# Last expert layer of a four-layer token model on one core: the first four slot tiles read after 13 of 19 scatters, experts 0 to 5 of the tile list from an early numbering, tile buffers in another region

## The chip, the core and the metric

The kernel runs on one core of a Trainium2 chip. The metric is device time in microseconds (us) of one execution; the time given is the median of three. TensorE (PE) does the matmuls, VectorE (DVE) and ScalarE (ACT) the elementwise work, GpSimd (POOL) issues the indirect transfers, SyncE (SP) the plain ones.

## The reference, cut to what matters

64 images of 37 tokens (36 patches and a class token), 2368 tokens of 256 features, go through a patch embedding, a state-space block, a mixture of experts, an attention block over the 37 tokens of an image, and a last mixture of experts. Each part adds to a residual `h` behind a layer norm. The change is in the last mixture, in which each token goes to one expert:

```
tokens = layernorm(h).reshape(-1, 256)                  # 2368 tokens
probs = softmax(tokens @ Wr + br)                       # 8 experts
expert = argmax(probs); max_prob = probs[expert]
y = relu(tokens @ W1[expert] + b1[expert]) @ W2[expert] + b2[expert]   # 256 -> 512 -> 256
out = h + y * max_prob
```

## The kernel before, in words

**Work of the last layer.** The 2368 tokens are cut into TT = 19 row tiles of 128 (the last has 64). Tokens are sorted by expert through memory: every token gets a slot number, its row (`h`, the normed vector, gate and token number; ROW = 514 words) is scattered to that row of the buffer `slots`, and then `slots` is read in ST = 26 slot tiles of 128 rows, each of which belongs to one expert. A slot tile is two matmuls against that expert's weights, which lie in SBUF, between transposes, and an indirect scatter of 128 rows to the output.

**Two halves of the numbering.** The router's logits of the first EARLY = 13 row tiles are there before the last of the eight chunks of attention is through. So the numbering is made in two parts, PARTS. In `dve_last`, `choose(0)`, `weigh(0)`, `count_of(0)`, `full_tiles()` and `number(0, ...)` number the tokens of row tiles 0 to 12: for each expert as many rows as fill whole slot tiles go to the front of the list (`full_end`, a running sum over the experts, says where each expert's full tiles end), the rest behind. Then come the last chunk's layer norm (`dve_center`, `dve_fold`, `dve_scale`; lines 453, 468, 474), then `choose(1)`, `weigh(1)`, `count_of(1)`, `other_tiles()` and `number(1, ...)` for row tiles 13 to 18. `find_owners` (line 2361 on) works out the expert of each of the 26 slot tiles into `expert_i` and raises `tiles_ready`.

**Rows to slots.** For each row tile t: PE turns `h` and the normed vector (`turn_rows`, lines 1515 and 1518), ACT copies 512 columns to `token_row[t % 8]` (`copy_rows`, line 1860), DVE writes gate and token number beside it (`tag`, lines 2328 and 2329), and POOL issues the indirect scatter (line 1099) when slot number, copy and tag are there. Its landing raises `rows_out[t % 8 // 2]`, which also guards the reuse of the eight row buffers. `tag(11)` to `tag(14)` stand behind `number(1, ...)` in DVE's order. A wait on these counters is exact only where no later transfer of the same counter can be in flight.

**Slots to tiles.** SP waits for all 19 scatters (line 984), loads slot tiles 0 to 3 (`load_rows`, line 990) into four buffers `slot_row`, and each later tile s + 4 once tile s is done with its buffer (`y_ready`, line 989). PE waits for all row copies, `tiles_ready` and the weights (lines 1609 to 1611), then turns the first tile (`turn_x`, line 1554) and goes on with `hidden` (line 1565), `turn_x` of the next tile, `outputs` of the tile before (line 1581) and `turn_hidden` (line 1573). DVE adds biases (lines 2415, 2424) and makes the output row (line 2430), ACT copies between (lines 1890, 1896, 1901), POOL scatters the output rows (line 1106). PE reads the expert of tile s from `expert_i` ahead of `hidden`.

**Buffers.** `token_row` and `slot_row` both begin at word 0 of `area`, so that no load of a slot tile may start before the scatters that read `token_row` are through. `gflat` is a region that is free after attention; before the change the scratch of `find_owners` (`spare`, `spare2`) lies in it.

Of the kernel before, what the change touches and what calls it, by code (L numbers as in the profile page):

```python
# [12 lines left out]
P = 128  # L13
# [4 lines left out]
CH = IC * L  # L18
NCH = NI // IC
D, HALVES = 256, 2  # L20
# [22 lines left out]
TT = 19  # L43
TP = TT * P
E8 = 8
# [8 lines left out]
HID1 = 512  # L54
ST = T // P + E8
assert ST % 4 == 2 and ST * P >= (T + E8 * (P - 1)) // P * P
ROW = 2 * D + 2
NR = 8
EARLY = 13
PARTS = ((0, EARLY), (EARLY, TT))  # L60
NOBODY = 1 << 30

F32, BF16, I32 = mybir.dt.float32, mybir.dt.bfloat16, mybir.dt.int32
# [41 lines left out]
def build(nc, small, dense, patches, w_lin, a_rows, up0, dn0, w1, w2, b1, b2, gates_dram, slots,  # L105
          rows_dram, delta_dram, late_rows, late_delta, h_dram, gate_dram, out):
    with ExitStack() as ctx:
# [3 lines left out]
        def sem(name):  # L111
            return ctx.enter_context(nc.semaphore(name))
# [46 lines left out]
        def carve(words, dt=F32):  # L159
            v = area[:, a_off[0]:a_off[0] + words]  # L160
            a_off[0] += words
            assert a_off[0] <= AREA, a_off[0]
            return v if dt == F32 else v.bitcast(dt)
# [81 lines left out]
        a_off[0] = 0  # L245

        token_row = [area[:, n * ROW:(n + 1) * ROW] for n in range(NR)]
        slot_row = [carve(ROW) for _ in range(4)]
        slot_xT = [carve(D).rearrange("p (k n) -> p k n", k=2) for _ in range(2)]
        hid_rT = [carve(HID1).rearrange("p (k n) -> p k n", k=4) for _ in range(2)]  # L250
        out_row = [carve(D) for _ in range(2)]
        assert max(a_off[0], NR * ROW) <= w_off
        a_off[0] = w_off + 2 * 32 * D
        b1r = carve(E8 * HID1)
        b2r = carve(E8 * D)
# [13 lines left out]
            home(18640 + n * E8, E8) for n in range(7)]  # L269
        bounds = home(18696, 3 * E8)  # L270
        full_tile = home(18720, E8 * TT).rearrange("p (e t) -> p e t", e=E8)
        spare = gflat[:, TT * 128:TT * 128 + 3 * ST * E8]
        spare2 = gflat[:, TT * 128 + 3 * ST * E8:TT * 128 + 3 * ST * E8 + ST]

        ps = ctx.enter_context(nc.psum_tensor("ps", [P, 8, 512], F32))

# [55 lines left out]
        MOE["moe1"] = {n: sem(f"moe1_{n}") for n in ("logits", "logits_copied", "logits_turned")}  # L332
        lg1, exp1 = sem("moe1_lg"), sem("moe1_exp")
        chosen, counted, slot_ready = sem("chosen"), sem("counted"), sem("slot_ready")
        tiles_ready = sem("tiles_ready")
        empty_set, empty_out, bias_in = sem("empty_set"), sem("empty_out"), sem("bias_in")
        token_set = sem("token_set")
        rows_ps, rows_copied, rows_tagged = sem("rows_ps"), sem("rows_copied"), sem("rows_tagged")
        rows_out = [sem(f"rows_out{n}") for n in range(NR // 2)]
        slots_in = [sem(f"slots_in{n}") for n in range(4)]  # L340
        x_turned, x_copied = sem("x_turned"), sem("x_copied")
        hid_ps, hid_biased, hid_relu = sem("hid_ps"), sem("hid_biased"), sem("hid_relu")
# [44 lines left out]
        def quarter(i, u):  # L387

            return i + (u + 2) // 4

        def slot_tiles(eng, step):

# [407 lines left out]
        def _(sp):  # L800
# [180 lines left out]
            sp.wait_ge(MOE["moe1"]["logits_turned"], 2)  # L981
            sp.dma_start(b2r, b2.partition_broadcast(P)).then_inc(bias_in, 16)
            for n in range(NR // 2):
                sp.wait_ge(rows_out[n], 16 * (len(range(2 * n, TT, NR)) + len(range(2 * n + 1, TT, NR))))

            def load_rows(i, u, first=False):
                s, j, r = tile(i, u)
# [3 lines left out]

            for u in range(-2, 2):
                load_rows(0, u, first=True)
            with sp.Fori(1, ST // 4) as i:
                for u in range(-2, 2):
                    load_rows(i, u)
# [5 lines left out]
        def _(pool):  # L1002
# [91 lines left out]
            for t in range(TT):  # L1094
                n = min(P, T - t * P)
                pool.wait_ge(slot_ready, 1 if t < EARLY else 2)
                pool.wait_ge(rows_tagged, t + 1)
                pool.wait_ge(rows_copied, t + 1)
                nc.gpsimd.indirect_dma_start(
                    out=slots, out_offset=bass.IndirectOffsetOnAxis(ap=slot_i[0:n, t:t + 1], axis=0),  # L1100
                    in_=token_row[t % NR][0:n, :], in_offset=None).then_inc(rows_out[t % NR // 2], 16)

            for s in range(ST):
                j = s % 2
# [11 lines left out]
        def _(pe):  # L1116
# [441 lines left out]
            def expert_of(s):  # L1558
                return pe.value_load(expert_i[0:1, ds(s, 1)], min_val=0, max_val=E8 - 1)
# [28 lines left out]
            def pe_tile(i, u, last=False):  # L1588
                s, j, r = tile(i, u)
                first = isinstance(i, int) and i == 0 and u == -2  # L1590

                alone = first or u == 0
                e = expert_of(s) if alone else loaded["this"]
                if not first:
                    before = expert_of(s - 1) if alone else loaded["before"]
                hidden(s, j, e)
                if not last:
                    turn_x(i, u + 1)
                if not first:
                    outputs(s - 1, 1 - j, before)  # L1600
                if u not in (-1, 3):
                    loaded["this"], loaded["before"] = expert_of(s + 1), e
                turn_hidden(s, j)


# [1 line left out]
            pe.sem_inc(hid_turned, 2)  # L1607
            pe.sem_inc(y_ps, 2)
            pe.wait_ge(rows_copied, TT)
            pe.wait_ge(tiles_ready, 1)  # L1610
            pe.wait_ge(ffn1_in, 32)
            turn_x(0, -2)
            slot_tiles(pe, pe_tile)
# [304 lines left out]
        def _(dve):  # L1918
# [427 lines left out]
            def other_tiles():  # L2346
# [9 lines left out]
                link(nc.vector.tensor_tensor(over_step, over_end, over, ALU.subtract))  # L2356
                link(nc.vector.tensor_tensor(over_step, over_step, S("e_over"), ALU.add))

            def find_owners():

                link(nc.vector.tensor_scalar(bounds[:, E8:2 * E8], S("e_next"), all_full, None, ALU.add))
                link(nc.vector.tensor_scalar(bounds[:, 2 * E8:3 * E8], over_end, bounds[:, 2 * E8 - 1:2 * E8], None,
                                             ALU.add))
                owner = spare.rearrange("p (s e) -> p s e", s=ST)
                link(nc.vector.tensor_tensor(owner, bc(S("slot_tile"), 2, 3 * E8), bc(bounds, 1, ST), ALU.is_ge))
                link(nc.vector.tensor_tensor(owner, owner, bc(S("owner_w"), 1, ST), ALU.mult))
                link(nc.vector.tensor_reduce(spare2, owner, AX, ALU.add))
                link(nc.vector.tensor_scalar(spare2, spare2, float(E8 - 1), None, ALU.min))
                nc.vector.tensor_copy(expert_i[:], spare2).then_inc(tiles_ready, 1)

            def dve_last():
                dve_scale(dve, ln, NCH - 2, 0)
                choose(0)
                weigh(0)
                dve.wait_ge(token_set, 1)
                for t in range(NR):
                    tag(t)
                add_projected(NCH - 1)
                count_of(0)
                full_tiles()  # L2380
                number(0, full_rows, first_row, step_row)
                dve_center(dve, ln, NCH - 1, 7)
                dve_fold(dve, ln, NCH - 1, 1)
                dve_scale(dve, ln, NCH - 1, 1)
                link(nc.vector.tensor_scalar(full_rows, full_rows, float(P), None, ALU.add))
                link(nc.vector.tensor_tensor(first_row, first_row, step_row, ALU.add))
                tag(NR)
                choose(1)
                tag(NR + 1)
                weigh(1)  # L2390
                tag(NR + 2)
                count_of(1)
                other_tiles()
                number(1, full_rows, first_row, over_step)
                for t in range(NR + 3, 2 * NR - 1):
                    tag(t)
                find_owners()
                for t in range(2 * NR - 1, TT):
                    tag(t)
# [152 lines left out]
```

## Time and profile before

| what | value |
|---|---|
| timed runs | 1063.68, 1064.86, 1068.71 us; median 1064.86 |
| span of the profiled execution, first to last instruction | 1058.0 us |
| the median less that span, taken as what lies around it | 6.9 us |
| PE, DVE, ACT, POOL busy in the span | 86%, 63%, 47%, 28% |
| mean granted clock of PE | 0.933 |
| PE's first instruction of the slot tiles | at 927.34 us |
| the profiled execution's end | 1058.0 us |

The profiled execution has no time of its own beside its span; the last line of the table's time part is therefore the difference of a median and a span. In every row below times are microseconds from the start of the span, durations of single instructions in the list by lines are ns, and L1565 is line 1565 of the kernel before. "x4" is four instructions merged into one row. A bracket gives the engine's idle time before the row and what ended it. A granted clock of 0.50 is 1.2 GHz, 1.00 is 2.4 GHz.

### The profile page before, as it was taken

How to read it: one execution, taken by the hardware profiler on the slowest of the kernel's cores; microseconds unless marked ns; L12 is line 12 of the kernel's file. 1: busy time of each engine (PE TensorE's matmuls, PEld its weight loads, DVE VectorE, ACT ScalarE, POOL GpSimd, SP SyncE). 2: the span in 40 equal slices, each digit the busy share in tenths (PEclk: the TensorE clock that was granted, in tenths of full speed). 3: DMA queues.
4: the chain of work that ended last, by engine and by line, in shares of the span. 5: the costliest groups of instructions: out<-in, count | busy, mean ns of one | idle time of the engine just before them, and what ended most of it. 6: DMA issues, size and time to landing. Idle time of an engine off the chain costs nothing.

```text
span 1058.0 us, 17620 instructions
## 1 busy us (share of the span) xinstructions
PE 908.9 (86%) x5865; PEld 585.8 (55%) x5866; DVE 667.1 (63%) x1146; ACT 500.9 (47%) x946; POOL 292.9 (28%) x357
## 2 busy tenths in 40 slices
PE   7997487778787776888999999899999997589996
PEld 6773443333333331546777777667676674356664
DVE  2543887899999999544555445367777786423332
ACT  1226677888988983243222222334544433223332
POOL 4932712224333440000000000164444431512122
PEclk9999759999999999899999999979999998579999
DMA  6273579554222115633112210000000002523230
GB/s 247 100 260 125 197 250 264 161 141 101 58 56 58 39 38 227 288 160 95 47 48 60 64 59 0 0 2 1 1 2 0 1 2 109 196 78 93 64 89 29
DMA packets 96401, 100.67 MB, mean 95 GB/s; under 512 B 64334, under 2 KB 81615, under 8 KB 94672
## 3 DMA queue, kind: packets, MB, share of 16 engines
q1 hardware_dynamic: 93600, 92.52, 27.7%
q0 software_dynamic: 2736, 7.30, 1.9%
q8 instruction: 39, 0.64, 0.3%
q14 instruction: 26, 0.21, 0.1%
HBM read 73.12 MB, written 39.18 MB: 106 GB/s over the span
## 4 chain that ended last, share of the span: by engine, by line
PE 59%; DVE 15%; issue 12%; ACT 6%; DMA 4%; SPq 3%; POOL 0%; ACTq 0%; another core or an unknown queue 0%; DVEq 0%; POOLq 0%
PE ps L567 9%; PE ps L629 8%; DVE mem L2099 6%; PE ps L1565 5%; PE ps L1130 5%; PE ps L1581 4%; PE ps L1460 3%; PE ps L1394 3%; PE ps L1249 2%; DVE mem L2083 2%; SPq L909 2%; PE ps L1406 2%; ACT mem L1706 2%; PE ps L1416 1%; PE ps L1209 1%
## 5 line engine op out<-in xcount | busy, mean ns | idle before, releaser
L1087 POOL TENSOR_TENSOR mem<-mem 128x296 f32<-128x296 f32 x128 | 86.9, 714 | 353.9 <-ACT mem L1801 313.6
L1706 ACT ACTIVATE mem<-ps 128x512 f32<-128x512 f32 x288 | 155.2, 615 | 25.9 <-PE ps L1209 17.1
L1064 POOL TENSOR_SCALAR mem<-mem,sm 128x16 f32<-128x16 f32 x148 | 104.6, 729 | 178.1 <-PE ps L1249 178.1
L567 PE MATMUL ps<-mem 128*128 (+1 forms) x384 | 110.2, 416 | 0.6 <-DVE mem L540 0.6
L1209 PEld LDWEIGHTS ps<-mem 64*128 64x128 bf16 x1140 | 62.9, 99 | 84.6 <-ACT mem L1706 64.1
L1216 PE MATMUL ps<-mem 64*128 64x512 bf16 x296 | 65.3, 405 | 50.0 <-DVE mem L2099 22.6
L629 PE MATMUL ps<-mem 128*128 128x296 f32 x352 | 100.7, 416 | 2.6 <-DVE mem L693 2.6
L653 ACT ACTIVATE mem<-ps 128x296 f32<-128x296 f32 x88 | 36.8, 418 | 136.9 <-PE ps L567 136.9
L1209 PE MATMUL ps<-mem 64*128 64x128 bf16 x1140 | 92.8, 230 | 6.5 <-ACT mem L1706 6.2
L2083 DVE TENSOR_TENSOR mem<-mem 128x1024 f32<-128x1024 f32 x72 | 87.9, 1220 | 15.0 <-ACT mem L1706 15.0
L1249 PE MATMUL ps<-mem 128*32 128x512 f32 x592 | 86.6, 658 | 7.8 <-issue 3.1
L2088 DVE TENSOR_TENSOR ps<-mem 128x1024 f32<-128x1024 f32 x72 | 88.3, 1226 | 6.4 <-ACT mem L1731 6.1
L1731 ACT ACTIVATE mem<-ps 128x1024 f32<-128x1024 f32 x74 | 75.7, 1023 | 27.7 <-PE ps L1216 27.0
L2099 DVE TENSOR_TENSOR mem<-mem,ps 128x1024 f32<-128x1024 f32 x72 | 87.2, 1211 | 2.1 <-PE ps L1216 2.1
L567 PEld LDWEIGHTS ps<-mem 128*128 128x128 f32 x384 | 73.2, 191 | 25.1 <-issue 2.1
L629 PEld LDWEIGHTS ps<-mem 128*128 128x128 f32 x352 | 67.0, 191 | 24.7 <-DVE mem L693 4.0
L693 DVE TENSOR_TENSOR mem<-mem 128x296 f32<-128x296 f32 x88 | 41.1, 467 | 36.5 <-ACT mem L653 34.4
L1216 PEld LDWEIGHTS ps<-mem 64*128 64x128 bf16 x296 | 17.3, 95 | 77.0 <-DVE ps L2088 39.6
L687 DVE TENSOR_TENSOR mem<-mem 128x296 f32<-128x296 f32 x64 | 29.9, 466 | 47.1 <-ACT mem L653 41.1
L1565 PE MATMUL ps<-mem 128*128 x104 | 52.4, 628 | 7.5 <-issue 6.9
L474 DVE TENSOR_TENSOR mem<-mem 128x592 f32<-128x592 f32 (+1 forms) x32 | 25.8, 806 | 46.6 <-ACT mem L447 46.6
L1130 PE MATMUL ps<-mem 128*128 128x288 f32 x192 | 50.5, 416 | 5.4 <-DMA mem<-in_patches 5.4
(259 smaller groups left out, 1581.1 us busy)
## 6 DMA issues: line engine op xcount, KB each, us to landing
mem<-gates SPq DMA_DIRECT2D x7, 1184.0 KB, 6.1
mem<-in_w SPq DMA_DIRECT2D x2, 4096.0 KB, 16.2
slots<-mem SPq DMA_DIRECT2D x1, 6682.0 KB, 23.6
mem<-slots SPq DMA_DIRECT2D x26, 257.0 KB, 2.7
mem<-in_patches SPq DMA_DIRECT2D x7, 864.0 KB, 4.6
mem<-factor_rows SPq DMA_DIRECT2D x296, 16.0 KB, 1.8
mem<-factor_rows SPq DMA_DIRECT2D x37, 128.0 KB, 2.3
mem<-delta_rows SPq DMA_DIRECT2D x9, 512.0 KB, 4.5
```

The costliest lines, as they stand in the source:

```text
L567: mm = nc.tensor.matmul(ps[:, bank, 0:CH], w[:, k, row0:row0 + P], xn[:, k, cols], start=(k == 0), stop=(k == HALVES - 1))
L629: mm = nc.tensor.matmul(ps[:, 1 + 2 * cj + m, 0:CH], dn_w[:, j - 2, m * P:(m + 1) * P], hid2[:, b, :], start=(j == 2 and n == nt), stop=(j ...
L1064: nc.gpsimd.tensor_scalar(c_win4[:, t % WINS * 2 + r, :, w0:w0 + 8].rearrange("p j (x i) -> p j x i", i=2)[:, :, :, i], c_all[:, r * 16:r ...
L1087: last = nc.gpsimd.tensor_tensor(kbd[p % 2][:, a, im, :, :], bc(kT[cj][:, a, t0:t0 + L], 1, 8), bc(mask, 2, L), ALU.mult)
L1130: mm = nc.tensor.matmul(ps[:, 2 * j + m, 0:IC * NP], wl[:, f, m * P:(m + 1) * P], xin[:, j, f, :], start=(f == 0), stop=(f == FK - 1))
L1209: mm = nc.tensor.matmul(ps[:, ring_bank(at_), e * BT:(e + 1) * BT], a_stat[64 * r:64 * r + 64, g, e, :], delta_in[b % 2][64 * r:64 * r + 6 ...
L1249: mm = nc.tensor.matmul(ps[32 * j:32 * j + 32, Y_BANK, :], c_win[:, win:win + 32], state(t, quad // 2)[:, quad % 2 * 512:quad % 2 * 512 + ...
L1565: mm = nc.tensor.matmul(ps[:, 2 + j, 0:HID1], slot_xT[j][:, k, :], w1s[:, k, ds(e * HID1, HID1)], start=(k == 0), stop=(k == 1))
L1706: nc.scalar.activation(decay_slots[b % 2][:, :, 4 * k:4 * k + 4], ps[:, ring_bank(at_), :].rearrange("p (e t) -> p t e", e=4), ACT.Exp).th ...
L2083: nc.vector.tensor_tensor(state(t, m), decay_of(t, m), state(t - 1, m), ALU.mult).then_inc(multed, 1)
L2088: nc.vector.tensor_tensor(ps[:, GROW_BANK:GROW_BANK + 2, :].rearrange("p b n -> p (b n)"), decay_of(t, m), state(t - 1, m), ALU.mult).then ...
L2099: nc.vector.tensor_tensor(now, now, ps[:, INJ_BANK:INJ_BANK + 2, :], ALU.add).then_inc(added, 1)
```

## The change

SP waits for the scatters of row tiles 0 to 12 alone, loads slot tiles 0 to 3, and then waits for the rest, before the load of tile 4. The scatter of row tile 13 raises a counter of its own, `row13_out`, since it would else be in flight on the counter of tiles 4, 5 and 12. DVE gets three more instructions behind `number(0, ...)`, `find_first_owners`, which find the experts of slot tiles 0 to FIRST_FULL - 1 = 5: 13 x 128 tokens over 8 experts leave at most 8 x 127 over, so that at least 648 rows, which is more than five tiles, lie in full tiles, and the first six tiles are full ones. `find_owners` writes the other 20. PE starts on `rows_copied`, `slot_ready` and `first_tiles`, and waits for `tiles_ready` within tile 5. The buffers of the slot tiles move to `gflat`, the scratch of the owners to the end of the region ahead of the weights.

```diff
 EARLY = 13
 PARTS = ((0, EARLY), (EARLY, TT))
+FIRST_FULL = -(-(EARLY * P - E8 * (P - 1)) // P)
...
-        slot_row = [carve(ROW) for _ in range(4)]
-        slot_xT = [carve(D).rearrange("p (k n) -> p k n", k=2) for _ in range(2)]
-        hid_rT = [carve(HID1).rearrange("p (k n) -> p k n", k=4) for _ in range(2)]
-        out_row = [carve(D) for _ in range(2)]
+        slot_row = [gflat[:, n * ROW:(n + 1) * ROW] for n in range(4)]
+        slot_xT = [gflat[:, 4 * ROW + n * D:4 * ROW + (n + 1) * D].rearrange("p (k n) -> p k n", k=2)
+                   for n in range(2)]
+        hid_rT = [gflat[:, 4 * ROW + 2 * D + n * HID1:4 * ROW + 2 * D + (n + 1) * HID1].rearrange(
+            "p (k n) -> p k n", k=4) for n in range(2)]
+        out_row = [gflat[:, 4 * ROW + 2 * D + 2 * HID1 + n * D:4 * ROW + 2 * D + 2 * HID1 + (n + 1) * D]
+                   for n in range(2)]
...
-        spare = gflat[:, TT * 128:TT * 128 + 3 * ST * E8]
-        spare2 = gflat[:, TT * 128 + 3 * ST * E8:TT * 128 + 3 * ST * E8 + ST]
+        spare = area[:, w_off - 3 * ST * E8 - ST:w_off - ST]
+        spare2 = area[:, w_off - ST:w_off]
...
+        def rows_scattered(n, end):
+
+            return 16 * len([t for t in range(end) if t % NR // 2 == n and t != EARLY])
...
             for n in range(NR // 2):
-                sp.wait_ge(rows_out[n], 16 * (len(range(2 * n, TT, NR)) + len(range(2 * n + 1, TT, NR))))
+                sp.wait_ge(rows_out[n], rows_scattered(n, EARLY))
...
             for u in range(-2, 2):
                 load_rows(0, u, first=True)
+            assert 4 < FIRST_FULL == 6
+            for n in range(NR // 2):
+                sp.wait_ge(rows_out[n], rows_scattered(n, TT))
+            sp.wait_ge(row13_out, 16)
...
-                    in_=token_row[t % NR][0:n, :], in_offset=None).then_inc(rows_out[t % NR // 2], 16)
+                    in_=token_row[t % NR][0:n, :], in_offset=None).then_inc(
+                        row13_out if t == EARLY else rows_out[t % NR // 2], 16)
...
+                if isinstance(i, int) and i == 0 and u == 3:
+                    pe.wait_ge(tiles_ready, 1)
                 turn_hidden(s, j)
...
             pe.wait_ge(rows_copied, TT)
-            pe.wait_ge(tiles_ready, 1)
+            pe.wait_ge(slot_ready, 2)
+            pe.wait_ge(first_tiles, 1)
             pe.wait_ge(ffn1_in, 32)
...
+            def find_first_owners():
+
+                owner = spare.rearrange("p (s e) -> p s e", s=ST)[:, 0:FIRST_FULL, 0:E8 - 1]
+                link(nc.vector.tensor_tensor(owner, bc(S("slot_tile")[:, 0:FIRST_FULL], 2, E8 - 1),
+                                             bc(bounds[:, 0:E8 - 1], 1, FIRST_FULL), ALU.is_ge))
+                link(nc.vector.tensor_reduce(spare2[:, 0:FIRST_FULL], owner, AX, ALU.add))
+                nc.vector.tensor_copy(expert_i[:, 0:FIRST_FULL], spare2[:, 0:FIRST_FULL]).then_inc(first_tiles, 1)
...
-                nc.vector.tensor_copy(expert_i[:], spare2).then_inc(tiles_ready, 1)
+                nc.vector.tensor_copy(expert_i[:, FIRST_FULL:ST], spare2[:, FIRST_FULL:ST]).then_inc(tiles_ready, 1)
...
                 number(0, full_rows, first_row, step_row)
+                find_first_owners()
                 dve_center(dve, ln, NCH - 1, 7)
```

`link` makes DVE's next instruction wait for the end of this one.

## Rows read from the trace of the kernel before

**Rows 1.** Who waited for whom, PE: us in total, times, longest

```profile
PE ps L1554 <- DMA mem<-slots: 13.0, 1, 13.0
```

**Rows 2.** Chain that ended last, 904 to 928 us: start, us, what

```profile
912.65 3.08 DMA slots<-mem,slot_i
...
921.79 2.60 DMA slots<-mem,slot_i
...
924.46 2.64 DMA mem<-slots
...
927.34 0.68 PE ps L1554 x2
```

**Rows 3.** The same chain over one slot tile, 943 to 949 us

```profile
945.29 1.72 PE ps L1565 x4
947.01 0.22 PE ps L1554 x2
947.23 1.73 PE ps L1581 x8
948.95 0.44 PE ps L1573 x4
```

**Rows 4.** Timeline of POOL, row tiles 1, 11, 12 and 18, and the first output scatter

```profile
895.42 0.96 POOL L1099 DMA_INDIRECT slots<-mem,slot_i  x1 [0.30 <-issue]
...
912.65 0.96 POOL L1099 DMA_INDIRECT slots<-mem,slot_i  x1 [2.25 <-DVE mem L2329]
913.91 1.25 POOL L1099 DMA_INDIRECT slots<-mem,slot_i  x1 [0.30 <-ACT mem L1860]
...
921.79 0.90 POOL L1099 DMA_INDIRECT slots<-mem,slot_i  x1 [0.30 <-issue]
941.68 1.00 POOL L1106 DMA_INDIRECT out_h<-mem,slot_token  x1 [18.98 <-DVE mem L2430]
```

**Rows 5.** Timeline of DVE and ACT, end of the first numbering and the last chunk's norm

```profile
892.81 0.17 DVE L2322 CAST slot_i<-slot_f 128x13 int32<-128x13 f32 x1
892.89 0.76 DVE L453 TENSOR_TENSOR mem<-mem,ps 128x592 f32<-128x592 f32 x1
893.69 0.70 ACT L437 ACTIVATE mem<-mem 128x592 f32<-128x592 f32 x1 [1.17 <-DVE mem L453]
...
898.54 0.15 DVE L2328 COPY mem<-gate 128x1 f32<-128x1 f32 x1 [0.71 <-DMA slots<-mem,slot_i]
```

**Rows 6.** Timeline of DVE and ACT, 902 to 916 us

```profile
902.23 0.20 DVE L2278 TENSOR_REDUCE mem<-mem 128x6 f32<-128x48 f32 x1
902.46 0.21 DVE L2279 TENSOR_TENSOR mem<-mem 128x48 f32<-128x48 f32 x1
...
915.42 0.18 DVE L2369 CAST expert_i<-mem 128x26 int32<-128x26 f32 x1
...
915.81 0.59 ACT L1860 ACTIVATE mem<-ps 64x512 f32<-64x512 f32 x1 [1.59 <-DMA slots<-mem,slot_i]
```

**Rows 7.** Line 990, the loads of slot tiles: time from issue to landing

```profile
DMA to landing us min/median/max: 2.5/2.7/3.4
```

**Rows 8.** PE by stretches of 0.8 us: length, busy (x), granted clock, DMA share, GB/s

```profile
895.60:896.40 0.80, 0.54 (x5) 0.75 0.85 329
...
912.40:913.20 0.80, 0.80 (x5) 0.58 0.00 0
...
914.00:914.80 0.80, 0.32 (x3) 1.00 0.81 314
...
916.40:917.20 0.80, 0.00 (x0) 0.55 0.32 118
...
936.40:937.20 0.80, 0.80 (x2) 0.65 0.00 0
```

**Rows 9.** Chain over the first slot tile, 928 us on

```profile
928.58 3.79 PE ps L1565 x4
```

More of the change, by code:

```diff
@@ L247, in build @@
         token_row = [area[:, n * ROW:(n + 1) * ROW] for n in range(NR)]
-        slot_row = [carve(ROW) for _ in range(4)]
-        slot_xT = [carve(D).rearrange("p (k n) -> p k n", k=2) for _ in range(2)]
-        hid_rT = [carve(HID1).rearrange("p (k n) -> p k n", k=4) for _ in range(2)]
-        out_row = [carve(D) for _ in range(2)]
-        assert max(a_off[0], NR * ROW) <= w_off
+        slot_row = [gflat[:, n * ROW:(n + 1) * ROW] for n in range(4)]
[5 more added lines that the diff above has]
+                   for n in range(2)]
+        assert 4 * ROW + 4 * D + 2 * HID1 <= 2 * E8 * CH and NR * ROW <= w_off - 3 * ST * E8 - ST
         a_off[0] = w_off + 2 * 32 * D
@@ L334, in build @@
         chosen, counted, slot_ready = sem("chosen"), sem("counted"), sem("slot_ready")
-        tiles_ready = sem("tiles_ready")
+        tiles_ready, first_tiles = sem("tiles_ready"), sem("first_tiles")
         empty_set, empty_out, bias_in = sem("empty_set"), sem("empty_out"), sem("bias_in")
@@ L339, in build @@
         rows_out = [sem(f"rows_out{n}") for n in range(NR // 2)]
+        row13_out = sem("row13_out")
         slots_in = [sem(f"slots_in{n}") for n in range(4)]
```

## The prediction

> **What bounds the kernel now.** I read the chain of waits first, at its end: from 927 us on it is PE alone, tile after tile. One slot tile in the steady state is 1.72 + 0.22 + 1.73 + 0.44 = 4.11 us [rows 3], and 26 of them fill the time to the end. So whatever moves PE's first slot tile moves the end by as much, unless the tiles themselves change. Next I read who waited for whom on PE: its longest single wait of this stage is 13.0 us, for the first load of a slot tile [rows 1]. The chain backward from there is a line of transfers [rows 2]: the scatter of row tile 18 is issued at 921.79 and has landed 2.60 us later, SP issues the first load at 924.46, that lands after 2.64 us, and 0.24 us later, at 927.34, PE turns the first tile. POOL issues the scatters one by one, 1.26 us apart where nothing holds it, so what lies between row tile 12 and row tile 18 is POOL's issue time [rows 4]. That PE is 86% busy over the whole span says nothing here: in this stretch it is idle.
>
> **The change, part by part.**
>
> *The wait shortened from 19 scatters to 13.* I need the moment at which the scatter of row tile 12 has landed; no row shows it, so I take it from its neighbours. It is issued at 913.91 and its issue takes 1.25 us, 0.29 more than the others [rows 4]. Two landings within the stream can be read. Row tile 11, issued at 912.65, landed after 3.08 us [rows 2]; row tile 1, issued at 895.42, released DVE's tag of row tile 8 at 898.54 [rows 4, 5], 3.1 us. The last of all took 2.60 us, with nothing behind it [rows 2]. Row tile 12 has six scatters behind it, so I take 3.08 + 0.29 = 3.37 us, which gives 917.28; the ends are 2.60 us (916.51) and 3.37 us.
>
> *Three DVE instructions put on the chain.* They stand between the cast that ends the first numbering and the centering of the last chunk, which follows it without a gap and which ACT waits for [rows 5]. From there the last chunk's norm, its logits, the second numbering and the tag of row tile 11 follow in turn, and POOL sat 2.25 us idle for that tag [rows 4]. So their whole length delays scatters 11 and 12. The compare has 6 x 7 outputs and the reduce 6; the nearest rows are a 128x48 operation of 0.21 and a reduce of the same of 0.20 us, the reduce 0.23 from its start to the next, the other then about 0.25 [rows 6]. The cast costs what the next instruction waits, 0.08 us, as the cast of the slot numbers did (892.81 to 892.89) [rows 5]. 0.25 + 0.23 + 0.08 = 0.56 us; the bounds are 0.3, the two at the fixed part of such an instruction, and 0.8, with a full cast of 0.18 [rows 6] and its link. Scatter 12 has then landed at 917.84, and SP issues 0.07 later, at 917.91.
>
> *The first load.* Before, 2.64 us with nothing else moving [rows 2]; the loads ranged from 2.5 to 3.4, median 2.7 [rows 7]. It now runs beside six scatters. While scatters are issued the DMA engines are between 0.32 busy at 118 GB/s and 0.85 at 329 [rows 8], so there is room, but not the whole. A scatter in the stream took 3.08 where the last took 2.60, 0.48 more; I add about that, 3.1 us, with 2.64 and 3.4 plus one issue distance of 1.26, 4.7, as the ends. Landing 921.0, PE 0.24 later, at 921.25. The page DMA: Bandwidth & Descriptors of the Trainium skill, section "Queues, rings and completion order", says that a transfer's increment of its semaphore is a strongly ordered write, behind every earlier write of that DMA engine, in whatever queue. By it the load would be reported only after the writes of the scatters begun before it, and the sum would be nearer to 1060.2 than to what I forecast; no row here has a load beside scatters, so I leave it to the second rival.
>
> *What hides the rest.* PE's other conditions: the row copies end at 915.81 + 0.59, so at about 917.0 with the delay, released by scatter 11 [rows 6]; `slot_ready` and `first_tiles` are earlier; all come before 921. `find_owners` is unchanged in size and ends at about 916.2 (915.42 + 0.18 + 0.56 [rows 6]), and PE needs it only in tile 5, more than 20 us later. Its cover is thus large. The load of tile 4 waits for all scatters, which land at 924.4 + 0.6, and for the first finished tile. POOL's first output scatter, at 941.68 before [rows 4], comes to about 935.6. Ten microseconds lie between, so that wait should cost nothing; without that cover it would stop PE at tile 4 for what the last scatter is late. SP's added waits are passed before. The buffers in another region change neither sizes nor engines: nothing, from about 0.3 us either way at the row of a load. The counter of row tile 13 adds no instruction.
>
> **The sum.** PE's first slot tile moves from 927.34 to 921.25, 6.1 us. The bounds of the terms alone are 3.7 (load 4.7 us, DVE 0.8, landing as taken) and 7.6 (landing at 916.51, DVE 0.3, load 2.64).
>
> *PE's clock.* It was granted 0.50 up to 912.9, rose, and fell back at 916.5, 2.2 us after PE's last matmul at 914.3 [rows 8]. PE now stands idle from about 914.9 to 921.25, still over 6 us, so it should again begin at 1.2 GHz. Before, it rose at 936.7, that is 9.4 us after the restart [rows 8]. Each microsecond of matmul at 1.2 GHz gives back half: four `hidden` matmuls took 3.79 us against 1.72 [rows 9, 3]. I carry the 9.4 us over unchanged in the main term, but I let it vary by 3 us, so 1.5 us of time. The page TensorE: Matmul & The Clock Gate, section "Part 1: The HAM clock gate", says that the moment of the rise differs from run to run of the same kernel. By it the sum could come out a microsecond or two to either side in one run; the 5 us spread of the three timed runs does not contradict it and does not show it either. As before was rather late against the first dense stretch of matmuls (928.58 on [rows 9]), I add 0.2 us of gain, and take 6.3 us. So the span goes from 1058.0 to 1051.7 us, and with the 6.9 us around it the time to 1058.6, against the median 1064.86.
>
> **The rivals.** What a measurement of this kernel can tell from no change is about 0.5%, 5.3 us, so the forecast is near that edge (1059.5).
>
> *The clock rises sooner.* PE restarts after a pause half as long, with the same work. For it: the matmuls from 928.58 on were dense for 3.8 us without a rise [rows 9]. Against: nothing ties it to the pause. If it comes 4 us sooner, 2 us more are gained: 1056.6.
>
> *The load pays for the traffic.* The first load, and the later landings in its wake, run beside scatters that move up to 329 GB/s [rows 8]. One more issue distance, 1.26, for the load, and as much again for scatter 12, whose issue of 1.25 us instead of 0.96 shows that POOL can be held up in this stretch [rows 4]: 1058.6 + 2.5 = 1061.1. The rule on ordered writes above would work this way too. For it: 3.08 against 2.60 for a scatter in the stream [rows 2]. Against: the free share of the engines.
>
> *It doesn't do what it says.* If scatters were reported only when the stream ends, the first loads would start where they do now, and the three DVE instructions would be left: 1064.86 + 0.6 = 1065.4. Against: the landings of row tiles 1 and 11 released DVE and ACT while later ones were in flight [rows 5, 6].
>
> *Slower: PE stays at 1.2 GHz in the first tiles.* The start falls at another moment, in a stage with pauses between matmuls, and the clock doesn't rise after two tiles. A tile then costs about 4.1 us more. It decides from 1.5 tiles on (6.3 / 4.1); from 2.8 tiles on it is slower by over 0.5%. For it: the granted clock fell at about 896 and rose only at about 912.9, though PE was mostly busy in between [rows 8]. Against: the order of work after the restart is the same as the one that brought the rise in 9.4 us. With four tiles more: 1058.6 + 16.4 = 1075.0.
>
> **How the numbers follow.** Forecast 0.57, clock sooner 0.20, load pays 0.15, no earlier start 0.05, clock stays low 0.03. The forecast's own range is 1057.3 to 1060.0; about 0.05 of its 0.57 lies beyond 1059.5. Faster by over 0.5%: 0.52 + 0.20 = 0.72. Within: 0.05 + 0.15 + 0.05 = 0.25. Slower: 0.03. The range goes down to the clock rival with a little beyond it, 1055.2, and up past the traffic rival to 1062.4; outside are the last two cases and the tails, under 0.2.
>
> **What would show it.** In the changed profile: three DVE instructions of 0.56 us ahead of L453's centering; SP's first load at 917.9; PE's wait for the first load about 6.5 us instead of 13.0; the first slot tile at 921.2; a steady tile of 4.11 us as now; no wait of PE for a load at tile 4; 0.50 as the clock at the restart and a rise some 9 us later. Wrong would make it: the first load issued after 920 (landing or DVE delay mis-sized), over 3.7 us to its landing (traffic), or a low clock over more than three tiles.

## The result, and the profile after

The median of nine runs is 1056.1 us (1050.72 to 1064.03), against 1063.68 us (1059.29 to 1068.71) for nine runs of the kernel before: a ratio of 0.9928, 95% interval 0.9902 to 0.9954, 7.6 us between the medians. The forecast was 1058.6.

The profiled execution of the changed kernel is its longest run: it took 1064.03 us with a span of 1062.2, 4 us more than the span of before. Single runs of one kernel lie 9 to 13 us apart, so that two spans can't be laid side by side. What can be compared is the stage of the change. Its mark is the cast that ends the first numbering, just ahead of where the kernels begin to differ on DVE: line 2322 at 892.81 before [rows 5], line 2339 at 904.78 after. From the mark to the end it was 165.19 us before and is 157.42 after, 7.8 us less, in line with the timed runs. All "stage times" below are counted from that mark. The lines of the changed kernel differ in number: 1554 is now 1568, 1565 is 1579, 1860 is 1877.

First the timeline of DVE and ACT at the mark (columns as in the rows of before):

```profile
904.78 0.17 DVE L2339 CAST slot_i<-slot_f 128x13 int32<-128x13 f32 x1
904.86 0.20 DVE L2379 TENSOR_TENSOR mem<-mem 128x42 f32<-128x42 f32 x1
905.10 0.20 DVE L2381 TENSOR_REDUCE mem<-mem 128x6 f32<-128x42 f32 x1
905.33 0.17 DVE L2382 CAST expert_i<-mem 128x6 int32<-128x6 f32 x1
905.40 0.76 DVE L462 TENSOR_TENSOR mem<-mem,ps 128x592 f32<-128x592 f32 x1
906.20 0.70 ACT L446 ACTIVATE mem<-mem 128x592 f32<-128x592 f32 x1 [1.72 <-DVE mem L462]
```

Between the cast and the centering stand the three new instructions, 0.62 us instead of 0.08 [rows 5], and ACT waits for the centering as before. Now POOL's scatters of row tiles 11, 12 and 18, from its timeline:

```profile
923.94 0.96 POOL L1112 DMA_INDIRECT slots<-mem,slot_i  x1 [2.53 <-ACT mem L1877]
925.20 1.25 POOL L1112 DMA_INDIRECT slots<-mem,slot_i  x1 [0.30 <-issue]
...
933.10 0.90 POOL L1112 DMA_INDIRECT slots<-mem,slot_i  x1 [0.30 <-issue]
```

and the chain that ended last, over the same stretch:

```profile
925.20 3.78 DMA slots<-mem,slot_i
...
929.12 3.25 DMA mem<-slots
932.38 0.25 issue
932.62 0.67 PE ps L1568 x2
...
933.32 0.39 ACT mem L1907
933.71 0.23 issue
933.94 3.79 PE ps L1579 x4
```

The reader is to see that the chain leaves the scatters at row tile 12, not 18 [rows 2]: the scatter issued at 925.20 lands at 928.98, SP issues the first load at 929.12, and PE's first tile begins at 932.62, before the scatter of row tile 18 has even been issued. PE's wait for the first load has gone from 13.0 us [rows 1] to 6.1 (who waited for whom, PE):

```profile
PE ps L1568 <- DMA mem<-slots: 6.1, 1, 6.1
```

PE's clock, by stretches (length, PE busy, granted clock, DMA share, GB/s):

```profile
914.30:918.00 3.70, 2.42 (x22) 0.96 0.89 204
918.00:921.30 3.30, 3.20 (x15) 0.50 0.88 332
921.30:928.20 6.90, 2.95 (x21) 0.99 0.51 192
928.20:932.60 4.40, 0.00 (x0) 0.50 0.86 209
932.60:938.20 5.60, 4.87 (x8) 0.50 0.73 282
938.20:945.60 7.40, 5.51 (x24) 0.99 0.00 0
```

PE restarts at 1.2 GHz as before, but the clock rises sooner. The last stretch has a granted clock of 0.99, so that its first 0.15 us were still low: the rise is at 938.36, 5.7 us after the restart. Read in the same way, the 0.65 of the stretch from 936.40 to 937.20 [rows 8] puts the rise of before at 936.96, 9.6 us after the restart (the prediction read 9.4). The clock also was at 2.4 GHz for part of the numbering.

One wait stands in the trace of before and in no other of this document. Ahead of the second count of tokens DVE sat idle for 1.45 us, and the profile names no engine of this core for it. First the line of before, then the same operation after:

```profile
906.70 0.21 DVE L2304 TENSOR_SCALAR mem<-ps 128x48 f32<-128x48 f32 x1 [1.45 <-remote]
...
917.93 0.20 DVE L2321 TENSOR_SCALAR mem<-ps 128x48 f32<-128x48 f32 x1
```

In stage time this operation begins at 13.89 before and at 13.15 after. Only one execution of before was profiled, so it is not known whether its timed runs have the wait too. If they don't, 1.45 of the 7.8 us of stage time are not the change's.

### The profile page after: what moved, and what is told of

The parts are those of the page before. It is cut to its first block, busy times and chain, and to the rows that moved or that the text cites. A ratio compares the mean times of both kernels' runs of the same rounds, so it can differ in the third digit from the quotient of the medians.

```text
span 1062.2 us, 17626 instructions
## 1 busy us (share of the span) xinstructions
PE 918.6 (86%) x5865; PEld 591.1 (56%) x5866; DVE 667.5 (63%) x1149; ACT 500.8 (47%) x946; POOL 296.5 (28%) x357
## 4 chain that ended last, share of the span: by engine, by line
PE 63%; DVE 15%; issue 11%; ACT 7%; DMA 2%; SPq 1%; ACTq 0%; POOL 0%; DVEq 0%; POOLq 0%
PE ps L576 9%; PE ps L638 8%; DVE mem L2116 5%; PE ps L1144 5%; PE ps L1579 5%; PE ps L1595 4%; PE ps L1263 3%; PE ps L1474 3%; PE ps L1408 3%; PE ps L1223 2%; PE ps L1274 2%; PE ps L1420 2%; DVE mem L2100 2%; ACT mem L1723 2%; PE ps L1230 2%
## 5 line engine op out<-in xcount | busy, mean ns | idle before, releaser
L1077 POOL TENSOR_SCALAR mem<-mem,sm 128x16 f32<-128x16 f32 x148 | 107.5, 748 | 186.1 <-PE ps L1263 186.1
L1223 PEld LDWEIGHTS ps<-mem 64*128 64x128 bf16 x1140 | 64.9, 101 | 89.3 <-ACT mem L1723 69.5
L1230 PE MATMUL ps<-mem 64*128 64x512 bf16 x296 | 69.3, 420 | 47.1 <-DVE ps L2105 21.0
L1223 PE MATMUL ps<-mem 64*128 64x128 bf16 x1140 | 95.6, 236 | 7.0 <-ACT mem L1723 6.6
L1230 PEld LDWEIGHTS ps<-mem 64*128 64x128 bf16 x296 | 18.6, 97 | 73.1 <-DVE ps L2105 36.4
```

What stands on the lines that cost most here:

```text
L1077: nc.gpsimd.tensor_scalar(c_win4[:, t % WINS * 2 + r, :, w0:w0 + 8].rearrange("p j (x i) -> p j x i", i=2)[:, :, :, i], c_all[:, r * 16:r ...
L1223: mm = nc.tensor.matmul(ps[:, ring_bank(at_), e * BT:(e + 1) * BT], a_stat[64 * r:64 * r + 64, g, e, :], delta_in[b % 2][64 * r:64 * r + 6 ...
L1230: return nc.tensor.matmul(ps[:, bank, :], b_in[t % INJ][rows, m, :], dx_in[t % INJ][rows, m, :, :].rearrange("p x n -> p (x n)"), start=st ...
```

## The experiments

All were timed in five rounds beside the kernel before. The ratios have intervals of 0.3 to 0.5% to either side, so that they tell a part of 7 us from none, but not a part of 1 us. Steps of that size are read in the profiles, by stage times, from one profile of each kernel; the two of the changed kernel differ by 0.1 to 0.3 us in every column. The table has them in one place: the first `slots` load of SP, PE's first tile, how long after it the clock rose, and the end.

| kernel | first load | first tile | rise after | end | ratio (95%) |
|---|---|---|---|---|---|
| before | 31.65 | 34.53 | 9.6 | 165.19 | 1 |
| changed | 24.34 | 27.84 | 5.7 | 157.42 | 0.9928 (0.9902 to 0.9954) |
| changed, again | 24.25 | 27.67 | 5.6 | 157.13 | 0.9943 (0.9916 to 0.9970) |
| e1 wait for all | 31.20 | 34.11 | 9.8 | 165.20 | 0.9990 (0.9951 to 1.0030) |
| e2 one search | 23.57 | 26.83 | 10.5 | 158.10 | 0.9950 (0.9920 to 0.9981) |
| e3 tags ahead | 22.39 | 26.80 | 10.4 | 158.23 | 0.9938 (0.9913 to 0.9964) |
| e4 five fillers | 24.09 | 27.72 | fell within it | 157.24 | 0.9940 (0.9912 to 0.9968) |
| e5 held scatters | 24.69 | 27.71 | 5.7 | 157.24 | 0.9930 (0.9901 to 0.9959) |
| e6 seven fillers | 23.75 | 27.07 | never fell | 155.04 | 0.9957 (0.9926 to 0.9989) |
| e7 early fillers | 22.10 | 25.68 | 4.3 | 154.94 | 0.9911 (0.9879 to 0.9944) |
| e8 all together | 20.55 | 24.67 | risen | 151.97 | 0.9885 (0.9833 to 0.9937) |
| e9 bias later | 23.89 | 27.39 | 9.9 | 158.65 | 0.9941 (0.9912 to 0.9970) |
| e10 all, bias later | 19.83 | 22.77 | fell within it | 151.79 | 0.9906 (0.9870 to 0.9942) |

**e1: is the gain the shortened wait?**

```diff
             for n in range(NR // 2):
-                sp.wait_ge(rows_out[n], rows_scattered(n, EARLY))
+                sp.wait_ge(rows_out[n], rows_scattered(n, TT))
+            sp.wait_ge(row13_out, 16)
```

(and the later copy of these waits removed)

> The changed kernel, with SP's wait for all 19 scatters put back ahead of the first four loads; first owners, PE's waits and the buffers stay as changed. Theory (the whole gain is the earlier first load): the gain is gone and the three DVE instructions are left, 0.6 us above the kernel before, ratio 1.000 to 1.002; in the trace SP's first load follows the landing of the last scatter and PE waits some 12.5 us for it. Rival (part of the gain is the place of the buffers or PE's lighter wait): ratio 0.998 or below, with the first load still after the last scatter.

```profile
926.46 2.78 DMA slots<-mem,slot_i
929.26 0.04 issue
929.30 2.67 DMA mem<-slots
931.97 0.25 issue
932.21 0.68 PE ps L1566 x2
```

This is the chain of e1, back in the old shape: the last scatter, then the load, then PE. PE waits 12.8 us for it. The ratio is 0.999, its interval holds the 1.000 to 1.002 of the theory and also the rival's 0.998; in stage time e1 ends where before ends, 165.20 against 165.19. That equality is made of two differences: e1's first tile is 0.42 us earlier (it pays 0.54 for the search, and lacks the 1.45 us wait of before), and the time from there to the end is 0.43 longer. So an effect of the buffers' place or of PE's lighter wait of a few tenths is not excluded. Against the changed kernel e1 differs in SP's wait alone, and ends 7.8 us later: 6.3 us of that are the start of the first tile, 1.4 the time from there to the first output scatter (14.4 against 13.0), in which the clock is low for 9.8 instead of 5.7 us. The gain is the wait, and what the clock does after it.

**e2: the price of the early search, and whether it is needed.**

```diff
-                find_first_owners()
...
-                nc.vector.tensor_copy(expert_i[:, FIRST_FULL:ST], spare2[:, FIRST_FULL:ST]).then_inc(tiles_ready, 1)
+                nc.vector.tensor_copy(expert_i[:], spare2).then_inc(tiles_ready, 1)
...
-            pe.wait_ge(slot_ready, 2)
-            pe.wait_ge(first_tiles, 1)
+            pe.wait_ge(tiles_ready, 1)
```

(and PE's wait in tile 5 removed)

> The changed kernel without the early search for owners: find_owners writes all 26 experts, PE waits for tiles_ready ahead of the first tile. Theory (the three DVE instructions lie on the chain, and the full search ends some 5 us before the first load has landed): 0.55 us less than the changed kernel, ratio about 0.992, the centering of the last chunk 0.08 us after the cast of the slot numbers instead of 0.62, PE's first tile still released by the load. Rival (PE needs the early experts): the first tile is released by DVE's find_owners and starts later, ratio 0.993 or above.

In e2's timeline the centering follows the cast after 0.09 us, as before the change:

```profile
901.50 0.17 DVE L2336 CAST slot_i<-slot_f 128x13 int32<-128x13 f32 x1
901.59 0.76 DVE L462 TENSOR_TENSOR mem<-mem,ps 128x592 f32<-128x592 f32 x1
...
928.33 0.66 PE L1568 MATMUL ps<-sm,mem 128*128 128x128 f32 x2 [5.57 <-DMA mem<-slots]
```

PE's first tile is still released by the load. The full search ends at 21.2 us of stage time, 5.6 us before PE's first tile at 26.83, so the early experts are not needed at all. The first tile starts 1.0 us earlier than in the changed kernel, 0.54 of it the search. But the end comes 0.7 us later (158.10), since the clock here rose 10.5 us after the restart (PE by stretches: the numbering, then from the first tile on):

```profile
904.60:918.30 13.70, 11.43 (x48) 0.50 0.75 251
...
928.33:938.80 10.47, 8.67 (x16) 0.50 0.39 153
938.80:944.00 5.20, 4.48 (x19) 0.99 0.08 19
```

The predicted half microsecond was not there to be measured: the ratio is 0.995, the rival's side of 0.993, for a reason that was not the rival's, and its interval holds 0.992 too.

**e3: what scatters 11 and 12 wait for.**

```diff
                 tag(NR + 2)
+                tag(NR + 3)
+                tag(NR + 4)
                 count_of(1)
...
-                for t in range(NR + 3, 2 * NR - 1):
+                for t in range(NR + 5, 2 * NR - 1):
```

> The changed kernel with the tags of row tiles 11 and 12 ahead of the second count instead of behind the second numbering. Theory (scatters 11 and 12 wait for the tags alone, 2.5 us of POOL idle): scatter 11 follows scatter 10 after 1.26 us, scatter 12 another 1.26 later with an issue of 0.96 us, the first load starts some 1.9 us earlier, ratio about 0.991 (2 us less than the changed kernel). Rival (the row copies of ACT hold them next, or the landing isn't set by the issue): POOL waits for ACT instead and the first load moves by under 0.7 us.

Scatters 10, 11 and 12 now follow each other (16.41, 17.68, 18.95) and the issue of 12 takes 0.96 us. The first load starts at 22.39, 1.95 earlier, as expected. The first tile, however, starts only 1.0 earlier:

```profile
919.46 4.17 DMA mem<-slots
923.63 0.24 issue
923.87 0.68 PE ps L1568 x2
```

The first load took 4.17 us beside the other scatters, the longest first load of all. With a rise of the clock after 10.4 us, nothing is left at the end (158.23 against 157.42).

**e5: the other scatters' traffic.**

```diff
                 pool.wait_ge(slot_ready, 1 if t < EARLY else 2)
+                if t == EARLY:
+                    pool.wait_ge(slots_in[0], 16)
```

> The changed kernel with POOL holding the scatter of row tile 13, and so the last six, until the first load has landed, so that the landing of scatter 12 and the first load have nothing beside them. Theory (the traffic of the other scatters costs 0.4 us at the landing of scatter 12 and 0.6 at the first load): scatter 12 lands 2.6 to 3.0 us after its issue instead of 3.8, the first load takes 2.6 to 2.7 instead of 3.25, the first tile starts some 1.4 us earlier; the last six scatters land about 37 us after the cast of the slot numbers, before tile 4's load wants them at about 40, and cost nothing. Rival (both are fixed latencies, slow in this trace by chance): 3.2 us and more for the load, no shift.

```profile
921.05 2.77 DMA mem<-slots
923.82 0.25 issue
924.07 0.67 PE ps L1570 x2
```

Half of the theory holds. With no scatter beside it the first load takes 2.77 us, against 3.25, 3.17, 3.0 and 4.17 in the changed kernel, its repeat, e2 and e3. But scatter 12, issued at 20.44, released SP only at 24.69, 4.25 us later (4.1 without SP's own 0.13), although nothing followed it. So its slow landing is not the traffic behind it. In e3 and e10, where it is issued ahead of the long search on DVE, its issue takes 0.96 instead of 1.25 us and it lands after about 3.3 and 3.15. That the search slows the landing fits these two, but not e8: there scatter 12 also went ahead of the search, with nothing behind it and an issue of 1.03 us, and landed after 3.86. So what makes it slow stays open. The first tile starts only 0.13 us earlier than in the changed kernel, not the 1.4 expected. The last six scatters were issued from 28.2 to 34.6 and cost nothing at tile 4.

**e4 and e6: PE's clock at the restart.**

```diff
                 for t in range(9, TT):
                     turn_rows(t)
+                keep_busy(5)      # 7 in e6
+
+            def keep_busy(n):
+
+                for _ in range(n):
+                    nc.tensor.matmul(ps[:, 5, :], ident, S("turn"), start=True, stop=True)
```

> The changed kernel with five matmuls of ident by a 128x512 constant into an unused PSUM bank behind the last row transpose, whose result nobody reads, to fill PE's wait for the first load. Theory (the 1.2 GHz at the restart follows from the pause): the first tile runs at 2.4 GHz, four hidden matmuls in 1.9 instead of 3.8 us, 2.4 us or more less than the changed kernel, ratio 0.989 to 0.991. If the clock is at 1.2 GHz when they start, they take about 8.5 us and delay the first tile by some 2 us instead. Rival (the clock does not depend on that pause): first tile still at 1.2 GHz, no change against the changed kernel, ratio 0.993.

> As e4 with seven filler matmuls instead of five, so that PE's last pause before the first tile is under 0.5 us instead of 1.8. Theory: the clock then stays at 2.4 GHz into the first tile, the four hidden matmuls take 1.9 us instead of 3.4 to 3.8, and the time from PE's first tile to the first output scatter falls from 12.9 to about 10.5 us; in all 2.4 us less than the changed kernel. Rival (the fall in e4 came of something else): again at 1.2 GHz in the first tile. If the fillers run past the landing, the first tile starts up to 1 us later.

With five fillers 1.8 us of pause were left. The transposes of the first tile ran at 2.4 GHz, then the clock fell and the four hidden matmuls took 3.40 us. With seven the pause was 0.8 us, and the clock stayed up. PE by stretches of e6, around its first tile at 926.23:

```profile
923.00:925.00 2.00, 2.00 (x6) 1.00 0.70 189
925.00:927.00 2.00, 0.83 (x3) 1.00 0.94 245
927.00:929.00 2.00, 1.21 (x3) 1.00 0.85 322
929.00:931.00 2.00, 0.99 (x4) 1.00 0.90 359
```

and in its chain the hidden matmuls of the first tile take 1.99 us instead of 3.79:

```profile
927.79 1.99 PE ps L1585 x4
```

From the first tile to the first output scatter it was 14.3 us before (48.87 - 34.53), 13.0 in the changed kernel, and 11.4 in e6, not the 10.5 expected. From the first tile to the end it was 130.66, 129.58 and 127.97. So by these profiles the low clock at the restart costs 2.7 us in the kernel before and 1.6 in the changed one. The timed runs of e6 (0.9957) don't show this; in them the fillers may have met a low clock, as the expectation of e4 says, but only one run was profiled.

**e7: the pauses in the numbering.** Two fillers ahead of `pe_var(...)` and one behind `turn_rows(6)` in `pe_last`.

> The changed kernel with two filler matmuls ahead of the variance of the last chunk and one behind the turn of row tile 6, where PE waits for DVE and ACT in the numbering. Theory (those pauses make the clock fall 3 us after the cast of the slot numbers, and every matmul up to about 16 us after it runs at 1.2 GHz): the four logits matmuls take 1.2 us instead of 2.6, the second cast comes 1 to 2 us earlier than 18.1 us after the first, and the first load as much earlier. Rival (the chain there is DVE and ACT): the matmuls are faster, but the cast moves by under 0.5 us.

The theory holds, with a size just above its upper end. PE's stretches in e7, from the mark at 896.76:

```profile
896.80:902.00 5.20, 3.32 (x11) 1.00 0.28 102
902.00:907.00 5.00, 3.64 (x23) 1.00 0.70 187
907.00:913.20 6.20, 3.34 (x26) 0.99 1.01 338
```

The clock didn't fall for 16 us. The second cast comes at 16.04 instead of 18.10, the first load at 22.10 instead of 24.34. The timed runs point the same way (median 1053.6, ratio 0.9911), but their interval holds the 0.9928 of the changed kernel too.

**e8, e9 and e10: parts together, and the bias load.**

> One search, tags of 11 and 12 ahead, last six scatters held until the first load has landed, fillers in the numbering (three) and three behind the last row transpose. Theory: the parts add, 0.55 (search) + 1.9 (tags) + 1.0 (traffic) + 1 to 2 (numbering at 2.4 GHz) + 2.4 (first tile at 2.4 GHz): some 6 to 7 us less than the changed kernel, ratio 0.987, the first tile about 23 us after the cast of the slot numbers. Rival (a second wait takes over, find_owners at 21.5 us or the row copies): the first tile is released by DVE or ACT, and 2 to 3 us less are left.

```profile
912.00 0.14 DVE L2353 COPY mem<-token 128x1 int32<-128x1 int32 x1
916.62 0.15 DVE L2352 COPY mem<-gate 128x1 f32<-128x1 f32 x1 [4.48 <-DMA slots<-mem,slot_i]
```

The rival's kind of thing happened, at another place. The tag of row tile 12, which e8 put ahead of the second count, waited 4.5 us for the landing of an earlier scatter from the same buffers, and the whole second numbering with it (second cast at 20.1). Scatters issued around SP's start of the 1 MB load of the second bias (7.3 us of stage time in e8, 7.9 in e7) landed late: 6.86 us after 10.2 in e8, 7.42 after 7.7 in e7. In e10, without that load, the one issued at 7.7 landed after 3.52.

PE's first tile in e8 was not released by its load. The three fillers behind the last row transpose met the low clock and ran past the end of `find_owners` at 925.37; the tile followed them:

```profile
921.98 4.38 PE L1567 MATMUL ps<-sm 128*128 128x512 f32 x6
926.20 0.38 PE L1578 MATMUL ps<-sm,mem 128*128 128x128 f32 x2
```

So in e8 the fillers cost up to 0.8 us of the start. e9 and e10 move the bias load:

```diff
             sp.wait_ge(MOE["moe1"]["logits_turned"], 2)
-            sp.dma_start(b2r, b2.partition_broadcast(P)).then_inc(bias_in, 16)
...
             assert 4 < FIRST_FULL == 6
+            sp.dma_start(b2r, b2.partition_broadcast(P)).then_inc(late_in, 16)
```

(DVE waits for it at its first output row)

> The changed kernel with the 1 MB load of the second bias moved from the middle of the numbering to behind the first four slot loads; DVE waits for it at its first output row. Theory (that load delays the landings of the scatters of row tiles 4 to 7, for which DVE and ACT then wait before they reuse a row buffer, and so the later scatters): scatter 9 issued at about 13 us after the cast of the slot numbers instead of 14.4 to 15.4, scatter 12 a few tenths to 1 us earlier, the bias landed by about 34 us, before the first output row at 38. Rival (the chain there is DVE's numbering, and the stalls are beside it): scatters 11 and 12 at 19.2 and 20.4 us as now.

> As e8 with the second bias loaded behind the first four slot loads. Theory (e8's numbering lost 4 us because the tags of row tiles 11 and 12, now ahead of it, waited for landings that the bias load held up): the second cast comes at about 16.5 us instead of 20.1, scatter 12 at about 15.6, the first tile at 21.5 to 22.5, ratio 0.984 to 0.986, 9 us and more less than before. Rival (the landings are slow without it too): the cast stays at 19 us or later, nothing gained over e8.

In the changed kernel alone (e9) it makes no difference: scatters 11 and 12 go at 18.97 and 20.23, 0.2 earlier, and scatter 9 is no earlier. The rival is right there. e9 ends 1.2 us later, with a rise of the clock after 9.9 us. In e10, where the tags stand ahead, the second cast falls from 20.07 to 16.28, scatter 12 goes at 16.54, and PE's first tile starts at 22.77 with a first load of 2.70 us. So in e8 it was the bias load that held the numbering. But the end gains only 0.2 us over e8 (151.79), for PE's clock fell within the first tile. The medians of e8 and e10, 1050.4 and 1050.9 us of six runs each, are the lowest of all; with so few runs their intervals (to 0.9937 and 0.9942) still hold the changed kernel's 0.9928.

**e11: the changed kernel again.**

> The changed kernel itself, again. Theory (the time at which the clock rises after PE's restart differs from run to run and not by the change): the first load again 24.3 us and the first tile 27 to 28 us after the cast of the slot numbers, the rise anywhere from 5.6 to 10.5 us after the first tile, ratio 0.990 to 0.996. Rival (the shorter pause brings the clock back sooner): the rise again within 6 us of the first tile.

```profile
926.00:931.60 5.60, 4.86 (x8) 0.50 0.72 282
931.60:932.40 0.80, 0.00 (x0) 0.97 0.00 0
```

Median 1056.13 of nine runs, ratio 0.9943. The first tile at 27.67, and again a rise 5.6 us after it (926.04 to 931.6). The theory that the rise falls at random found no support in two profiles of the same kernel; the rival's rise within 6 us came, but its reason fails in e2, e3 and e9.

## Why the prediction was right, and where it was off

- **What bounds, and that the start of PE's first tile sets the end.** Right. The start moved by 6.69 us of stage time, the end by 7.77, and e1 gave all of it back at the end. Of the two bounds of the sum, 7.6 us comes out of its terms; the other does not: a load of 4.7 us and 0.8 us on DVE leave 4.25 of the 6.1 us, not 3.7.
- **Three DVE instructions on the chain, 0.56 us.** Measured 0.54, shown by the changed kernel (0.62 against 0.08) and by e2 (0.09).
- **Issue of scatter 12.** Forecast 0.56 later than before, at 21.66 of stage time. It came at 20.42, and at 20.3 to 20.5 in e1, e4, e5 and the repeat too, 1.24 us of gain that no term had. It is the wait of 1.45 us ahead of the second count, which the prediction carried over from the profile of before without pricing it, and which the profiles of the changed kernel don't have. The clock, which the changed kernel had at 2.4 GHz from 9.7 to 13.1, is not the reason: e6 and e9 have the same three instructions, stayed at 1.2 GHz from about 3.2 until about 17, and had the second cast at 17.75 and 17.91, against 18.10 in the changed kernel and 18.78 before. From the count to the cast it is 4.85 to 4.95 us in all of them. Why DVE waited in that one profile stays open. That the path runs through this cast is right: the profile puts POOL's wait for scatter 11 down to ACT's copy, which ends at nearly the same time, but scatter 11 follows the second cast after 1.05 or 1.06 us before, after, and in e1, e2, e6, e7 and e9.
- **Landing of scatter 12, 3.37 us.** 3.78 in the changed kernel, and its repeat has the same. 0.41 of loss. That traffic behind it makes the landing slow was a wrong reason: e5 took the traffic away, and it was 4.1.
- **First load beside the scatters, 3.1 us.** 3.25 and 3.17. The traffic as the cause is shown by e5 (2.77) and e10 (2.70). The page DMA: Bandwidth & Descriptors of the Trainium skill, section "Queues, rings and completion order", has the rule on ordered writes that the prediction cites with its 1060.2; by it the load would be reported behind the scatters' writes. The changed kernel's load is 0.6 us slower than the 2.64 of before [rows 2], not 1.6 to 2. Only e3's 4.17 has the size, so the trace does not decide on the rule. 6.1 + 1.24 - 0.41 - 0.15 is 6.8, within 0.1 of the measured 6.69. That the start came so near to the forecast is in part luck: without the 1.45 us wait of before it would have moved by 5.2 us.
- **PE's clock, carried over at 9.4 us with 0.2 us of gain.** This is the term that failed: the rise came after 5.7 us, not 9.4, with 1.35 us of gain (13.0 against 14.3 us from the first tile to the first output scatter). It was the first rival, given 0.20, at a little over half of its size; its reason, the shorter pause, does not hold. e2, e3 and e9 had pauses as short (5.6 to 7.1 us) and rose after 9.9 to 10.5 us, e1 with the long one after 9.8.
- **No wait at tile 4, none for the experts, nothing for the buffers' place.** No wait of PE for a load shows at tile 4. The rest of the loop loses 0.3 us (7.77 against 6.69 + 1.35), and e1 loses about as much; whether that is the buffers' place was not tried.
- **The sum.** 6.3 us were forecast, 7.6 measured between medians, 7.0 in the repeat. Of the difference of 1.5 in the profiles, the clock makes 1.15 and the start 0.6, less the 0.3 lost later. The 6.9 us that were taken as lying around the span are in fact 1.8 (1064.03 - 1062.2); the rest was that the profiled run of before was a short one. It cancels in the forecast.

## What to carry to other kernels

Where an engine waits for a whole batch of transfers to read only the first part of it, a wait for the part moves the engine's start by the issue time of the rest, less what the transfers cost each other: here 7.9 us of issue gave 6.3 (e1 against the changed kernel), since the awaited scatter landed 1.0 and the first load 0.6 us slower. It needs its own semaphore wherever a later transfer of the same count may be in flight. Look then at what was put on the chain to allow it: here the early search cost 0.54 us and was not needed, because in e2 the full search ended 5.3 us before the data. And price PE's restart after a wait by itself, at both levels of its clock, because by the profiles it is worth up to 2.7 us here, over a third of the 7.6 that the change gained. Last, before a saving is read off against a single profile, look there for waits that no other profile of the same work has: one of 1.45 us stands in the basis here.

## What the runs showed of the hardware, not expected

- With the same work after the restart, the clock rose 5.6 to 5.7 us after the first tile in the changed kernel, its repeat and e5 (starts at 27.67 to 27.84 us of stage time), and 9.9 to 10.5 us after it in e2, e3 and e9 (starts at 26.80 to 27.39). PE's pause before the restart does not sort them: 6.1, 6.5 and 6.5 us in the first three, 5.6, 6.4 and 7.1 in the others. What does stays open, for the two groups differ in their start and also in the clock's course before it: in the first the clock had risen at 9.4 to 9.7 within the numbering and fallen again by 13.1, in the second it stayed at 1.2 GHz from about 3.2 to 16.8 or 16.9. e1 had the early rise too (at 9.8), and took 9.8 us at its start. No run set one of these apart. A start that is 1 us earlier may so end 0.7 us later, as e2 did. The page TensorE: Matmul & The Clock Gate of the Trainium skill, section "Part 1: The HAM clock gate", lets the moment depend on when the work falls and says it varies from run to run. The two profiles of the changed kernel agree within 0.2 us; the two groups, which differ by 0.3 to 1.0 us in their start, are 4 to 5 us apart.
- A scatter of 257 KB lands in 2.6 to 4.1 us in these traces, in 6.9 to 7.4 beside a 1 MB broadcast load, and a 257 KB load in 2.7 alone and 3.0 to 4.2 beside such scatters.
